# Norms of q and k by 32-wide tiles of the array, the scan's second chunk in the ramp rounds, the state's update at the end of its round

## The diff under test

In the norm stage the squares of four groups are kept, and `sum_squares` issues four matmuls of 32 output columns each, which write rows 0 to 31, 32 to 63 and so on of one bank; `spread_norm` issues four matmuls of 32 rows each into four banks. The root and the inverse now work on 128 partitions. The inverse, the spreads and the scalings of a sequence lie in the slot of the next one. All four `au` projections come first. The norm stage takes 64 positions of the decay, not 128; the second 64 go into the four ramp rounds. In each round `read_state` and `fade` move ahead to l = 5, `start_xt` to l = 4, and the state's `update` from l = 1 of the next round to the end of its own. In the diff, lines that go out of the norm stage are left out; they stand in the functions above. GpSimd's building of the two constant tiles is left out as well.

```diff
--- before.py
+++ after.py
@@ -272,12 +272,14 @@
 
         used[0] = early_end
         NQK = 2 * HP
-        sq_buf = region([2, T])
-        nrm = region([T])[0:2 * NQK]
-        nrm_e = region([T])[0:2 * NQK]
-        au_sig = region([T])[0:R]
-        pick = region([NQK, 2 * NQK])
-        spread = region([NQK, P])[0:2 * NQK]
+        GROUPS = 4
+        ROWS = P // GROUPS
+        sq_buf = region([NQK, T])
+        nrm = region([T])
+        nrm_e = region([T])
+        au_sig = region([2, T])[0:R]
+        pick = region([2, ROWS])
+        spread = region([2, P])
         neg_mem = mom[:, 4, 0:HP * B]
         mem = aT.rearrange("p a (b t) -> p (a b) t", b=B)
         PAIR = T // B
@@ -309,85 +311,110 @@
             ve.scalar_tensor_tensor(neg_mem, mem[:, :, t], 1.0, mem[:, :, t], ALU.is_gt, ALU.subtract)\
                 .then_inc(fired, 1)
+        group_rows = [slice(ROWS * g, ROWS * g + ROWS) for g in range(GROUPS)]
         with nc.Block() as block:
             @block.vector
             def _(ve):
                 ve.memset(neg_mem, 0.0).then_inc(fired, 1)
                 ve.wait_ge(sd_ok, HP)
...
+                def keep_au(b):
+                    ve.wait_ge(au_sg, b + 1)
+                    ve.scalar_tensor_tensor(auT[:, tokens(b)], bank[b][0:R, :], v("b_au", 0, R), au_sig[:, b % 2],
+                                            ALU.add, ALU.mult).then_inc(au_ok, 1)
+                def invert(b):
+                    ve.wait_ge(nrm_ok, b + 1)
+                    if b:
+                        ve.wait_ge(bc_mm, 2 * b)
+                    ve.tensor_scalar(nrm_e, nrm, 1e-6, None, ALU.add).then_inc(nrm_add, 1)
+                    ve.wait_ge(nrm_add, b + 1)
+                    ve.reciprocal(nrm_e, nrm_e).then_inc(nrm_inv, 1)
+                def scale(b, j):
+                    ve.wait_ge(bc_mm, 2 * b + j // GROUPS + 1)
+                    ve.wait_ge(raw_ok, b * NQK + j + 1)
+                    ve.tensor_tensor(qk_dst(j, tokens(b)), qk_dst(j, tokens(b)), bank[4 + j % GROUPS][:, :], ALU.mult)\
                         .then_inc(qk_ok, 1)
                 for b in range(B + 1):
                     for j in range(NQK):
                         if b < B:
...
+                            for t in range(2 * (b * NQK + j), 2 * (b * NQK + j) + 2):
                                 charge(ve, t)
                                 fire(ve, t)
...
+                        if b == 0 and j < B:
+                            keep_au(j)
+                        if b and j == 1:
+                            invert(b - 1)
+                        if b and j in (3, 4):
+                            scale(b - 1, 2 * (j - 3))
+                            scale(b - 1, 2 * (j - 3) + 1)
+                        if b and j in (6, 7):
+                            scale(b - 1, 2 * (j - 4))
+                            scale(b - 1, 2 * (j - 4) + 1)
             @block.tensor
             def _(pe):
                 for hp in range(HP):
...
+                    pe.matmul(bank[4 + hp][:, :], wsp_sb[:, hp, :], in_pair(hT[:, :], 0), start=True, stop=True)\
                         .then_inc(sd_mm, 1)
...
+                for b in range(B):
+                    pe.matmul(bank[b][0:R, :], wau_sb[:, :], hT[:, tokens(b)], start=True, stop=True).then_inc(au_mm, 1)
+                def project(b, j):
                     n = b * NQK + j
+                    if n < 2:
+                        pe.wait_ge(au_ok, n + 1)
+                    else:
+                        pe.wait_ge(sq_ok, n - 1)
+                    pe.matmul(bank[j % 2][:, :], (wq_sb if j < HP else wk_sb)[:, j % HP, :], hT[:, tokens(b)],
+                              start=True, stop=True).then_inc(qk_mm, 1)
+                def drive_later(s):
+                    if s:
+                        pe.wait_ge(sd_ok, HP + s)
+                    else:
+                        pe.wait_ge(au_ok, 3)
+                    pe.matmul(bank[2][:, :], wsp_sb[:, s % HP, :], in_pair(hT[:, :], 1 + s // HP),
+                              start=True, stop=True).then_inc(sd_mm, 1)
+                def sum_squares(b, h):
+                    pe.wait_ge(sq_ok, b * NQK + GROUPS * h + GROUPS)
+                    if h == 0:
+                        if b:
+                            pe.wait_ge(nrm_ok, b)
+                        else:
+                            pe.wait_ge(au_ok, B)
+                            pe.wait_ge(mconst, 10)
+                    for g, rows in enumerate(group_rows):
+                        last = pe.matmul(bank[3][rows, :], pick[:, h, :], sq_buf[:, GROUPS * h + g, :],
+                                         start=h == 0, stop=h == 1, skip_group_check=True)
+                    last.then_inc(ss_mm, 1)
+                def spread_norm(b, h):
                     pe.wait_ge(nrm_inv, b + 1)
...
+                    pe.wait_ge(sd_ok, HP)
+                    pe.wait_ge(qk_ok, b * NQK + GROUPS * h)
+                    for g, rows in enumerate(group_rows):
+                        last = pe.matmul(bank[4 + g][:, :], spread[rows, h, :], nrm_e[rows, :], start=True, stop=True)
+                    last.then_inc(bc_mm, 1)
                 for b in range(B + 1):
...
                     for j in range(NQK):
                         if b < B:
...
+                            project(b, j)
+                            if j in (1, 3, 5):
+                                drive_later(b * SDS + j // 2)
+                        if b and j == 0:
+                            sum_squares(b - 1, 1)
+                        if b and j == 2:
+                            spread_norm(b - 1, 0)
+                        if b < B and j == 4:
+                            sum_squares(b, 0)
+                        if b and j == 5:
+                            spread_norm(b - 1, 1)
             @block.scalar
             def _(ac):
@@ -395,45 +422,48 @@
                     ac.wait_ge(sd_mm, n + 1)
                     ac.mul(in_pair(aT[:, hp], k), ps.rearrange("p (b t) -> p b t", b=B), 2.0).then_inc(sd_ok, 1)
+                def root(b):
+                    ac.wait_ge(ss_mm, 2 * b + 2)
+                    if b:
+                        ac.wait_ge(nrm_add, b)
+                    ac.activation(nrm, bank[3][:, :], ACT.Sqrt).then_inc(nrm_ok, 1)
                 for hp in range(HP):
...
+                    keep_drive(hp, 0, hp, bank[4 + hp])
                 for b in range(B):
                     ac.wait_ge(au_mm, b + 1)
...
+                    if b >= 2:
+                        ac.wait_ge(au_ok, b - 1)
+                    ac.activation(au_sig[:, b % 2], bank[b][0:R, :], ACT.Sigmoid, bias=v("b_au", 0, R)).then_inc(au_sg, 1)
+                for b in range(B):
                     for j in range(NQK):
                         n = b * NQK + j
                         ac.wait_ge(qk_mm, n + 1)
...
+                        ac.copy(qk_dst(j, tokens(b)), bank[j % 2][:, :]).then_inc(raw_ok, 1)
+                        if b:
+                            ac.wait_ge(ss_mm, 2 * (b - 1) + j // GROUPS + 1)
+                        ac.activation(sq_buf[:, j, :], bank[j % 2][:, :], ACT.Square).then_inc(sq_ok, 1)
+                        if j in (1, 3, 5):
+                            s = b * SDS + j // 2
+                            keep_drive(HP + s, 1 + s // HP, s % HP, bank[2])
+                        if b and j == 1:
+                            root(b - 1)
+                root(B - 1)
             @block.gpsimd
...
@@ -567,7 +597,7 @@
                 return Gate(i) if 0 <= i < GATES else None
 
             def at_scan(i):
-                return i * QUARTER if 2 * HP <= i < GATES else None
+                return i * QUARTER if HP <= i < GATES else None
 
             for i in range(-7, ROUNDS + 1):
                 body(*[at_round(i + k) for k in (-1, 0, 1, 2, 3)], at_gate(i + 7), at_gate(i + 6),
@@ -747,9 +777,6 @@
                         if nxt and l < NINV:
                             add_x(nxt, l)
                         spike(scan, h + 1)
-                        if l == 1 and prev:
-                            update(prev, 0)
-                            update(prev, 1)
                         if aft:
                             prefix(aft, l)
                         spike(scan, h + 2)
@@ -773,6 +800,9 @@
                         if l == 4 and aft2:
                             scale_query(aft2)
                     spike(scan, 6 * NINV)
+                    if cur:
+                        update(cur, 0)
+                        update(cur, 1)
                     if gate:
                         alpha(gate)
                     if aft2:
@@ -954,7 +984,9 @@
                             if l == 4:
                                 solve(cur)
                             if l == 5:
+                                read_state(cur, 0)
                                 write_state(cur)
+                                read_state(cur, 1)
                         if nxt and l < NINV:
```

(53 more changed lines are left out.)

## The computation

```python
q = q / (norm(q, axis=-1) + EPS)        # 8 heads of 64
k = k / (norm(k, axis=-1) + EPS)
sd = h @ w_spike
ab = silu(h @ w_au + b_au) @ w_ad + b_ad
def step(carry, inp):
    s, mem = carry
    qt, kt, vt, sdt, abt, bbt = inp
    mem = DECAY * mem + sdt
    spike = (mem > THR)                 # in value
    mem = mem - spike * THR
    alpha = sigmoid(abt + alpha_spike * spike)
    beta = sigmoid(bbt + sum(spike * beta_spike))
    # where no spike of the head: alpha = 1, beta = 0
    s = s * alpha
    u = einsum('bhd,bhdv->bhv', kt, s)
    s = s - beta * einsum('bhd,bhv->bhdv', kt, u)
    s = s + beta * einsum('bhd,bhv->bhdv', kt, vt)
    out = einsum('bhdv,bhd->bhv', s, qt)
```

## The kernel as it stood

| | before |
|---|---|
| time, median of 3 (lowest to highest) | 1432.69 us (1431.52 to 1444.1) |
| the profiled execution's own time | 1437.39 us |
| its span | 1435.7 us |
| busy: TensorE, VectorE, ScalarE, GpSimd | 1197.7, 735.1, 519.8, 204.8 us |
| mean granted clock of TensorE | 0.893 |
| norm stage: first decay instruction to last scaling | 56.6 to 207.8 us |
| 62 to 170 us: TensorE, VectorE, ScalarE busy, clock | 97.8, 62.7, 44.0 of 108 us, 0.84 |
| 210 to 250 us (ramp): granted clock | 0.50 |
| 300 to 600 us (rounds): TensorE, VectorE busy, clock | 276.3, 219.0 of 300 us, 0.91 |
| 600 to 860 us (rounds): TensorE, VectorE busy, clock | 240.0, 172.0 of 260 us, 0.97 |

### One profiled run, no edit

The page is one execution under the profiler, slowest core; times in us unless marked ns, Lnnn a source line. Parts: engine busy times, 40 slices in busy tenths (PEclk is TensorE's granted clock), DMA queues, the critical chain, the costliest instruction groups (busy, mean ns, idle before and its releaser), DMA issues. The chain is left out here.

```text
span 1435.7 us, 41273 instructions
## 1 busy us (share of the span) xinstructions
PE 1197.7 (83%) x17200; PEld 824.4 (57%) x17200; DVE 735.1 (51%) x2526; ACT 519.8 (36%) x1455; POOL 204.8 (14%) x390
## 2 busy tenths in 40 slices
PE   2599966899999999999999988587997798799778
PEld 1112113777777787777888876346455444644554
DVE  4746554777777776777766652126124212612421
ACT  2434311134443344344444444144225324421532
POOL 4100021012112111221122221202001100200110
PEclk9979865599999999999999999689998998999899
DMA  2000000000000000000000000300000000000000
GB/s 73 0 1 0 1 0 0 3 3 3 3 3 4 3 4 3 3 4 3 3 4 4 4 4 3 120 8 1 0 15 0 0 7 7 0 0 15 0 0 7
DMA packets 11733, 11.40 MB, mean 8 GB/s; under 512 B 1532, under 2 KB 9840, under 8 KB 11568
## 3 DMA queue, kind: packets, MB, share of 16 engines
q1 hardware_dynamic: 11567, 9.01, 2.1%
HBM read 7.96 MB, written 1.05 MB: 6 GB/s over the span
## 5 line engine op out<-in xcount | busy, mean ns | idle before, releaser
L849 PE MATMUL banks<-work 64*64 64x32 f32 x2048 | 89.1, 229 | 35.7 <-DVE work L701 33.1
L849 PEld LDWEIGHTS banks<-work 64*64 64x64 f32 x2048 | 78.9, 145 | 65.5 <-issue 54.2
L986 ACT COPY work<-banks 128x128 f32<-128x128 f32 x160 | 42.8, 267 | 194.0 <-PE banks L839 194.0
L696 DVE TENSOR_TENSOR work<-work,banks 128x128 f32<-128x128 f32 x128 | 36.9, 289 | 148.3 <-PE banks L849 148.2
L859 PE MATMUL banks<-work 64*64 64x32 f32 x2560 | 111.0, 227 | 0.5 <-issue 0.4
L809 PE MATMUL banks<-work 64*64 64x64 f32 x3072 | 104.9, 240 | 7.2 <-DVE gates L691 6.5
L839 PE MATMUL banks<-work,gates 64*64 64x32 f32 x2560 | 110.5, 226 | 0.0
L305 DVE SCALAR_TENSOR_TENSOR gates<-mom,gates 128x16 f32<-128x16 f32 x512 | 103.3, 202 | 10.8 <-ACT gates L396 6.1
L839 PEld LDWEIGHTS banks<-work,gates 64*64 64x64 f32 x2560 | 97.5, 143 | 10.2 <-issue 9.9
L309 DVE SCALAR_TENSOR_TENSOR mom<-gates 128x16 f32<-128x16 f32 x512 | 99.9, 195 | 6.0
L859 PEld LDWEIGHTS banks<-work 64*64 64x64 f32 x2560 | 101.3, 148 | 0.9 <-issue 0.6
(11 more groups left out here) (226 smaller groups left out, 2475.2 us busy)
## 6 DMA issues: line engine op xcount, KB each, us to landing
work<-in_x_dram SPq DMA_DIRECT2D x5, 256.0 KB, 2.9
out_dram<-work SPq DMA_DIRECT2D x4, 256.0 KB, 2.3
gates<-in_w_ff_dram SPq DMA_DIRECT2D x3, 256.0 KB, 4.8
wv_sb<-in_wv_dram SPq DMA_DIRECT2D x1, 512.0 KB, 4.5
work<-in_w_out_dram SPq DMA_DIRECT2D x1, 512.0 KB, 4.9
gates<-in_x_Wq_dram SPq DMA_DIRECT2D x1, 512.0 KB, 6.3
gates<-in_x_Wk_dram SPq DMA_DIRECT2D x1, 512.0 KB, 6.9
gates<-in_x_Wv_dram SPq DMA_DIRECT2D x1, 512.0 KB, 7.8
```

What stands on the lines that cost most here:

```text
L849: last = pe.matmul(packed(psZX, l)[rows, hp], XT[rows, n.two, hp], first_half(Z[:, l - 1], l)[rows, hp], start=True, stop=True)
L986: ac.copy(first_half(Z[:, l - 1], l), packed(psZX, l)).then_inc(z_ok, 1)
```

## Expected

TensorE was taken to pace the norm stage before, a dependency chain after, and TensorE's wait behind the update to cost the rounds. -53, +9 and -13 gave -57, less some for a lower clock: 1378 us, range 1355 to 1402 us.

## Measured

Run time went down by 6.8%.

| | before | after |
|---|---|---|
| time, median of 4 (lowest to highest) | 1432.11 us (1428.14 to 1444.1) | 1341.37 us (1329.31 to 1352.95) |
| ratio after to before, 95% interval | | 0.9324 (0.925 to 0.9398) |
| the profiled execution's own time, its clock | 1437.39 us, 0.893 | 1329.31 us, 0.909 |
| start to the first gate instruction | 209.0 us | 155.4 us |
| ramp: first gate instruction to first scaled key | 35.5 us | 39.5 us |

The kernel became 91 us faster; the forecast was 54.7 us. The execution that was profiled after is the fastest of its four, so the stages in the table add up to 108 us, 17 more than the medians. The four executions after differ by 24 us, and their clocks go along: 0.909 at 1329.31 us, 0.889 at 1352.95 us. The ratio leaves out the one of 1352.95 us as a slow run, 1.8% above the fastest; the medians take all four.

What follows compares the result with a forecast made beforehand.

Steps and rivals of the forecast that it cites:

- The norm stage: Stage normalising q and k: fewer TensorE steps, then a chain sets 20.5 us a slot; 98 us against 151, -53.
- The decay moved into the ramp: Four ramp rounds: the 64 decay steps moved there lengthen each from 6.8 us to 8.5 to 9, +9 us in all.
- The rounds: Steady rounds: the update moved into VectorE's idle 0.90 us saves 0.6 us for 20 rounds with decay steps, -13 us.
- a risk of loss in the norm stage: Matmuls serial, waits hold the clock at half: norm stage gives nothing; with ramp and rounds +40, about 1473 us; slower 0.02.
- The allowance for a lower clock: Off the -57 sum: some gain lost to a lower clock, since TensorE idles some microseconds in every norm-stage slot; forecast 1378 us.

## Review

### Why the forecast was too small

**The norm stage: right.** The step was that TensorE's 16 sums and spreads a sequence shrink to four steps, and that a chain through root, inverse, spread and scalings then sets a slot of 20.5 us and a stage of 98 us against 151. The slot measured 20.8 us and the stage 96.0 us (56.9 to 152.9), 55 us less. Four matmuls, eight passes, took 1.06 us where one with two passes had taken 1.03. The Trainium skill, page "TensorE: Matmul & The Clock Gate", section "Part 3: Packing small matmuls — row/col tiling", states that matmuls in different row or column groups of the array run at the same time, and gives 3.07 times for four tiles of 32 rows and 512 columns. The trace agrees with the rule and shows about 3.9 times for the spreads here (4 x 1.12 us for single ones of 16 rows before, against 1.14 us for four of 32 rows side by side), which is the figure to go by.

**The decay moved into the ramp: the sign was right, the size too large, and no gain of the move can be seen.** The forecast put 9 us on the ramp for 64 positions of the decay; it grew from 35.5 to 39.5 us, a round from 6.81 to 7.95 us. With these 64 positions put back into the norm stage the kernel took 1340.01 us, against 1341.37 us: they fit between VectorE's waits there.

**The rounds: this is the step that failed.** It read: the state's update on VectorE stands ahead of work that TensorE waits for, at the round's end it can fall into an idle 0.90 us of VectorE, 0.6 us for 20 rounds, -13 us. The mechanism was right, and so was the idle time. The waits for `add_xt` at TensorE's first product fell from 33.1 to 18.9 us over all rounds, 14.2 us, and the idle part of the stretch with decay steps by 10.3 us; VectorE's own idle time, into which the update was to fall, went from 41.0 to 19.1 us. The size was wrong, because the wait was priced by its own length. With the change of the rounds alone the kernel gained 43.9 us. What was left out is the granted clock: 0.92 in the rounds with decay steps before and 1.00 after, and the busy time of nearly the same TensorE passes went down from 357.6 to 317.9 us, 39.7 of the 50 us there. About 31 us of it is the clock, estimated as 8% of 388 us. What the other 8 or 9 us are stays open. The early reads of the state may have a part in them: with the new norm stage and the update in its old place, the kernel with early reads is 4.7 us faster than the one with late reads, at the same clock of 0.92, but that is less than the intervals can tell apart. The 0.91 stood in the table of the kernel before, and the forecast used the clock only as a risk of loss in the norm stage, not as something that the rounds could get back.

**The main cause of the miss is shown by exchange.** With the update alone put back to l = 1, the kernel took 1383.74 us and its rounds' clock was 0.92. With the update left at the round's end and two unrelated additions put where it had stood, it took 1383.46 us, with a clock of 0.97 in its fastest execution. With one such addition it took 1344.2 us at a clock of 1.00. The lighter norm stage in front is not the reason: with the old norm stage and the change of the rounds alone the clock in them is 0.99. Nor are the early reads, which were kept while the update was put back, nor the update as such. What goes along with the clock is how long TensorE stands still at that place: up to 1.1 us before and with the update put back, up to 0.8 us after, up to 0.9 us with one addition, up to 1.4 us with two. So the main cause of the 91 us, beside the 46 us of norm stage and ramp, is that VectorE's work ahead of `add_xt` got shorter, TensorE's wait for it with it, and its clock in the rounds rose from 0.92 to 1.00. The Trainium skill, same page, section "HAM oscillation — how this bites in real kernels", tells of a kernel whose clock falls at the idle gap of every turn of its loop, where it waits some 3 to 5 us for a DMA, and that pays for it each time. The traces here agree in kind, not in size: the gap was 1.11 us, and about every second one was followed by a fall.

**The sum.** Forecast: -53, +9, -13, together -57, of which 2 were taken off for a lower clock. By the medians: -45.7 for norm stage and ramp together with the rounds as before, -43.9 for the rounds alone, -90.7 for both. The allowance for a lower clock went the wrong way: the norm stage has the clock it had (0.84 against 0.83 over the stage), the rounds a better one.

What stays open: with a 1.1 us wait the clock fell in about every second round, not in each (at 577.10 us the same 1.10 us wait was followed by a clock of 1.00); with the decay back in the norm stage it fell once behind a wait of 0.67 us, and with the rounds alone changed once behind one of 0.70 us; and the executions of the kernel after differ by 24 us with their clocks (0.909 to 0.889). No run here tells what decides that.

### What to carry to other kernels

Where the profile shows a granted clock under 1.00 in a loop that TensorE fills, look with a fine cut for the idle time ahead of each fall and price it by what the clock costs behind it, not by its own length: here 10 us of idle time went and some 31 us of what the lower clock had cost went with it. An instruction of another engine that stands ahead of what TensorE waits for is worth moving even into a place that looks just as busy, as long as some idle time of that other engine covers it. Small matmuls on 32 rows or 32 columns are worth issuing four at a time when TensorE sets the pace; work of another engine beside them, which already fits, needs no move.

### What the hardware showed unexpectedly

- A single wait of 1.11 us of TensorE in a stretch that is otherwise nearly full was followed by more than 6 us at half clock. Behind waits of up to 0.8 us (kernel after) and 0.9 us (one addition) at the same place the clock stayed at 1.00 in the rounds with decay steps; with the decay back in the norm stage it fell once, behind a wait of 0.67 us.
- The cost grows much faster than the wait: one extra VectorE addition a round cost 3 us in all, two cost 42 us.
- The same VectorE instruction on 128 x 256 elements, the first of the gates, took 6.67 us before, 4.33 us after and 1.04 us with the decay back in the norm stage, each time beside GpSimd's fills of the same 7.5 us or so; usually it takes 0.29 us. In each of the three it ended 0.14 or 0.15 us after one of these fills had ended, the third, the second and the first of them: at 215.67 us behind a fill up to 215.52, at 159.68 behind 159.54, at 159.08 behind 158.93. No kernel was run with a fill moved.
- An inverse of 512 elements took 3.34 us on 16 partitions and 3.35 us on 128.
